# Two layers of cross attention and feed-forward on eight cores: another order of the loads, the bias lines on SyncE's queue, shorter pieces, new orders and PSUM homes

## Chip, cores and metric

One Trainium2 chip, eight cores. Each core computes one row of the batch with the same program; nothing is exchanged between cores. The metric is the device time in microseconds of the slowest core, the median of several runs.

## What is computed

`x` is (8, 512, 256), the context (8, 64, 256). Each row of the batch passes through four blocks, each with a layer norm ahead of it and a residual behind it:

```python
# layer 0, attention: 16 heads of 16, keys and values from the context
q, k, v = x @ wq, ctx @ wk, ctx @ wv
scores = q @ k.T + rel_bias[bucket(key - query)]     # a table of 32 buckets x 16 heads
x = x + (softmax(scores) @ v) @ wo
# layer 0, feed-forward: 8 experts, the best one for each token
logits = xt @ router_w + router_b
y = max(softmax(logits)) * (xt @ expert_w[idx] + expert_b[idx])
# layer 1, attention with biases, no relative positions
# layer 1, feed-forward with ternary weights and a low-rank side path
scale = clip(mean(abs(w), axis=1), 1e-5); tern = clip(round(w / scale), -1, 1)
h = relu(x @ (tern_fc * scale).T + gate * side(x)) ** 2
y = h @ (tern_proj * scale).T
```

## The kernel before

The 512 tokens are four tiles of 128 partitions, worked on in two halves (`CH = 2`): piece `c = 0` is tiles 2 and 3, `c = 1` is tiles 0 and 1. Only the second half meets a position bias that differs from token to token (`biased`, L173).

The program is written as pieces by name. Each engine has a list of pieces and halves in the order in which it runs them (`PROGRAMS`, L109): `m0/1` is the piece `m0` of half 1. An engine works its list strictly in order and waits within a piece for semaphores. Each product has one or more of the eight PSUM banks as its home (`HOMES`, L92), a digit for each bank; `turn` (L141) counts how often TensorE's list has used the bank before, and `free` makes the piece wait until that earlier use is read out.

Names that matter. Loads on SyncE: `ls` (side weights `u`, `vfb`), `lx` (input), `lq0`, `lk0` (first query and key weights), `lc` (context), `le` (expert weights, 2 MB), `lp` and `lf` (projection and hidden weights, 1 MB each), `lv0`, `lv1` (value and output weights), `lb`, `lk1`, `lr`. ScalarE issues the loads of all constants and of the bias table.

Bias: `bl` on TensorE multiplies a one-hot table with the bias table into lines (one for each distance), ScalarE and VectorE copy them out (float32 and bf16), and ScalarE stores them to memory (`line_store`, L536, three DMAs, 21 KB). SyncE reads them back with a shift for each key: `bm` into `bmax` (L377, 320 KB) and `bt` into `bst` (L385, 640 KB); both wait for the store.

First attention: `x0` transposes the normalised input, `q0` the queries, `ka0` and `va0` keys and values, `kb0` on GpSimd masks the keys by head. `m0` makes scores in bf16 from which VectorE takes maxima, `t0` transposes these. `s0` makes the scores in float32 and for the second half adds `bst` (L1186, 16 passes), `z0` subtracts the maxima, ScalarE exponentiates, `w0` and `v0` are the sums and the weighted values, `d0` transposes the sums, `r0` spreads their inverses, `o0` is the output product with the residual behind it on VectorE. Layer 1 has the same with 1.

Experts: `x1` transposes, ScalarE and VectorE split into high and low fp16 parts, `g` is the router, `h` and `b` the chosen bias, `ea0` to `eb3` the eight experts in pairs for the two tiles of a half, six passes each. ScalarE gates the first four and GpSimd adds them (`e0`, `e1` on POOL), VectorE adds the others (`e2`, `e3`). `es`, `et`, `we` scale and split the expert weights. `st`, `tf`, `tw`, `tg`, `tx` make the ternary weights; SyncE transposes them by DMA.

Last block: `x3`, the side path `l`, hidden pieces `c0` to `c3`, output pieces `pa`, `pb` and their ends `ya`, `yb`, then the stores.

## Time and profile before

| | |
|---|---|
| median of 3 runs | 138.46 us (137.94 to 138.52) |
| span of the profiled execution, slowest core | 136.7 us |
| spans of the eight cores | 131.7 to 136.7 us |
| TensorE busy | 100.3 us, 73% |
| VectorE busy | 82.2 us, 60% |
| ScalarE, GpSimd busy | 66.0 us, 44.1 us |
| moved by DMA | 10.47 MB |

The span runs from the first to the last instruction of the core; the measured time also holds what lies around it. Some sizes from the page's list of DMA issues: `ew` 2048 KB, `wp` and `wfc` 1024 each, each `wvo` 512, each half of `x` 256, `wq` and `wk` 256 each, constants 233.5, `u` 64, `ctx` 64, `vfb` 17, each half of `bst` 320, `bmax` 256 and 64. The time is not one engine's: the page shows TensorE's busy share change between 0 and 9 tenths over the span, so the views that go by time (chain, timeline, stretches) say more than the totals.

### The profile page before, as it was taken

The page shows a single profiled execution, that of the slowest core. Times are in us where ns is not written, and L with a number is a line of the kernel's source. Part 1 is how long each engine was busy: PE and PEld are TensorE (multiplying, and loading weights), DVE is VectorE, ACT ScalarE, POOL GpSimd, SP SyncE. Part 2 cuts the span into 40 slices and gives each one's busy share as a digit, 9 for nine tenths or more (in the row PEclk, how much of TensorE's full clock was granted, in tenths as well). Part 3 has the DMA queues.
Part 4 walks back from the last instruction along what each step waited for, and adds up shares of the span by engine and source line. Part 5 has one row for each costly group of instructions (what it writes and reads, how often), then busy time and mean ns, then how long its engine had stood idle before and what let it go on. Part 6 is the DMA issues. An engine that isn't in the chain of part 4 may idle for free.

```text
span 136.7 us, 2125 instructions; the slowest of 8 cores (131.7 to 136.7 us)
## 1 busy us (share of the span) xinstructions
PE 100.3 (73%) x726; PEld 65.9 (48%) x726; DVE 82.2 (60%) x203; ACT 66.0 (48%) x147; POOL 44.1 (32%) x65
## 2 busy tenths in 40 slices
PE   0507868720698958999792999789397947999990
PEld 0407545310674645454340345564344835887870
DVE  0149074800008797789999969897804775357782
ACT  3000598533819999685620000345686011799700
POOL 8522600000000020209999440500082030279530
PEclk9999999996589999999999689999999996899999
DMA  3999539998600000000003860003003000000004
GB/s 100 181 278 294 188 94 182 302 234 243 242 2 2 0 5 0 0 0 0 0 5 66 190 128 0 0 5 70 7 8 73 0 0 0 5 0 0 5 0 153
DMA packets 9070, 10.47 MB, mean 77 GB/s; under 512 B 6428, under 2 KB 7364, under 8 KB 8676
## 3 DMA queue, kind: packets, MB, share of 16 engines
q1 hardware_dynamic: 8148, 10.07, 28.5%
q10 hardware_dynamic: 912, 0.26, 0.9%
q8 instruction: 6, 0.10, 0.3%
q14 instruction: 4, 0.03, 0.1%
HBM read 8.48 MB, written 0.55 MB: 66 GB/s over the span
## 4 chain that ended last, share of the span: by engine, by line
PE 29%; DVE 21%; DMA 21%; ACT 18%; issue 4%; SPq 2%; POOL 2%; ACTq 1%; DVEq 0%; POOLq 0%
PE ps L1054 12%; DMA bst<-bias_lines 11%; DMA bias_lines<-lines 7%; ACT prob L585 5%; PE ps L1186 4%; DMA x<-x 3%; PE ps L1371 3%; ACT wfc_s L666 3%; PE ps L1372 3%; DVE tpn L980 2%; DVE x L928 2%; ACT prob L686 2%; PE ps L1111 2%; DVE ewl L808 2%; ACT ewh L613 2%
## 5 line engine op out<-in xcount | busy, mean ns | idle before, releaser
L450 POOL TENSOR_TENSOR rstd<-ve,neghalf 128x2 f32<-128x2 f32 x8 | 5.6, 695 | 56.4 <-DVE ve L827 56.4
L1054 PE MATMUL ps<-ewh,xh 128*128 128x512 f16 x32 | 12.9, 404 | 4.2 <-DVEq L921 2.7
L553 ACT ACTIVATE xT<-ps 128x512 f32<-128x512 f32 x4 | 2.4, 597 | 24.9 <-PE ps L1111 24.9
L1054 PE MATMUL ps<-ewl,xh 128*128 128x512 f16 x32 | 12.8, 401 | 0.0
L1054 PE MATMUL ps<-ewh,xl 128*128 128x512 f16 x32 | 12.7, 398 | 0.0
L859 DVE TENSOR_REDUCE mx<-ps 128x8 bf16<-128x512 f32 x16 | 10.0, 684 | 3.1 <-PE ps L1054 3.1
L517 POOL TENSOR_TENSOR ew_s<-prob 128x512 f32<-128x512 f32 x7 | 8.4, 1212 | 7.0 <-ACT prob L686 6.9
L1186 PE MATMUL ps<-bst,con_s 128*128 128x160 f32 x16 | 5.0, 480 | 7.2 <-DMA bst<-bias_lines 7.2
L585 ACT ACTIVATE prob<-ps 128x512 f32<-128x512 f32 x16 | 8.3, 603 | 3.3 <-PE ps L1199 3.3
L1011 DVE TENSOR_TENSOR rl<-ew_s,rh 128x512 f16<-128x512 f32 x8 | 7.0, 897 | 4.6 <-POOL ew_s L517 4.6
L1111 PE MATMUL ps<-con_s,xn 128*128 128x128 f32 x32 | 6.2, 335 | 3.8 <-DVE xn L834 3.8
L750 DVE COPY vb<-ps 64x128 f32<-64x128 f32 x2 | 0.6, 288 | 13.8 <-PE ps L1076 13.8
L1351 PE MATMUL ps<-xh,tfc 128*128 128x256 f16 x32 | 8.2, 282 | 0.0
L1352 PE MATMUL ps<-xl,tfc 128*128 128x256 f16 x32 | 8.2, 282 | 0.0
L821 DVE BATCH_NORM_STATS2 st<-x 128x6 f32<-128x256 f32 x8 | 3.0, 418 | 8.5 <-DMA x<-x 8.2
L1186 PEld LDWEIGHTS ps<-bst,con_s 128*128 128x128 f32 x16 | 4.1, 279 | 7.9 <-DMA bst<-bias_lines 7.6
L1054 PEld LDWEIGHTS ps<-ewh,xh 128*128 128x128 f16 x32 | 3.2, 100 | 9.5 <-issue 3.8
L1054 PE MATMUL ps<-wvo_s,att 128*128 128x256 f32 x32 | 7.4, 380 | 0.0
L1371 PE MATMUL ps<-tpj,rh 128*128 128x256 bf16 x32 | 7.1, 273 | 0.3 <-DVE rl L1011 0.3
L1111 PEld LDWEIGHTS ps<-con_s,xn 128*128 128x128 f32 x32 | 4.8, 177 | 5.1 <-issue 4.5
L928 DVE SCALAR_TENSOR_TENSOR x<-ps,gse,x 128x256 f32<-128x256 f32 x16 | 6.7, 477 | 0.8 <-PE ps L1054 0.6
L1372 PE MATMUL ps<-tpj,rl 128*128 128x256 bf16 x32 | 7.1, 273 | 0.0
(183 smaller groups left out, 265.1 us busy)
## 6 DMA issues: line engine op xcount, KB each, us to landing
ew_s<-ew SPq DMA_DIRECT2D x1, 2048.0 KB, 13.3
wp_s<-wp SPq DMA_DIRECT2D x1, 1024.0 KB, 7.5
wfc_s<-wfc SPq DMA_DIRECT2D x1, 1024.0 KB, 13.6
wvo_s<-wvo SPq DMA_DIRECT2D x2, 512.0 KB, 10.0
bst<-bias_lines SPq DMA_DIRECT2D x2, 320.0 KB, 13.8
x<-x SPq DMA_DIRECT2D x2, 256.0 KB, 5.8
wkq_s<-wkq SPq DMA_DIRECT2D x1, 512.0 KB, 15.5
out<-x SPq DMA_DIRECT2D x4, 128.0 KB, 1.8
```

The lines of the kernel that those rows point to most:

```text
L517: pool.tensor_tensor(sq[:, ms, cols(c)], relu[:, ms, cols(c)], relu[:, ms, cols(c)], ALU.mult).then_inc(sq_ready[j][c], 1)
L585: act.activation(prob[l][:].rearrange("p (m r) t -> p m r t", m=KT)[:, :, r, cols(c)], psum(f"s{l}", c, r)[:].rearrange("p (m t) -> p m t" ...
L859: dve.tensor_reduce(dst, src, X, ALU.max).then_inc(emptied(f"m{l}", c, k)[0], 1)
L928: return dve.scalar_tensor_tensor(xs[2][:, i], psum(expert_piece(ep, ii), c)[:, h * D:(h + 1) * D], gse[:, i, e:e + 1], xs[2][:, i], ALU.m ...
L1011: dve.tensor_tensor(rl[:, ms, cols(c)], sq[:, ms, cols(c)], rh[:, ms, cols(c)], ALU.subtract).then_inc(rl_ready[j][c], 1)
L1054: last = pe.matmul(dst, lhsT, rhs, start=n == 0, stop=n == len(terms) - 1)
L1111: last = pe.transpose(psum(name, c)[:, k * W + ii * P:k * W + (ii + 1) * P], xn[n][:, first_tile(c) + ii, k * P:(k + 1) * P], ident)
L1186: pe.matmul(psum(f"s{l}", c, r)[:, m * W:m * W + TB], ident, bst[:, :, m * PJ + r], start=False, stop=False, skip_group_check=True)
L1351: pe.matmul(dst, tfc[:, m, k], xh[3][:, k, cols(c)], start=k == 0, stop=False)
L1352: pe.matmul(dst, tfc[:, m, k], xl[3][:, k, cols(c)], start=False, stop=False)
L1371: pe.matmul(psum(name, c)[:, 0:D], rh[:, m, cs_], tpj[:, :, m], start=m == 0, stop=False)
L1372: last = pe.matmul(psum(name, c)[:, 0:D], rl[:, m, cs_], tpj[:, :, m], start=False, stop=m == FT - 1)
```

## The change

- The constants are loaded in two parts: the one-hot table's 32 used rows by ScalarE at once, the rest by SyncE. The context, the constants and the first half of `x` are SyncE's first loads; the expert weights come in two loads with a semaphore each.
- The bias lines are stored by SyncE (`bs`), behind the loads of the experts, `wp` and `wvo0`; `lf` is issued next, then `bm` and `bt`. ScalarE and VectorE only copy the lines.
- Pieces are cut: one maximum product and one maximum each (`m00` to `m13`), one exponential each (`z00` to `z13`), one tile of output (`oa`, `ob`), one tile of normalisation (`n0b`, `n0c`), the bias products apart (`sb`), the float32 queries apart (`p1`), the router's choice in three (`g`, `oh`, `gs`), masked keys in two (`k00`, `k10`), row sums, rounding and the conversion in parts, the output of the last block in four pieces for each tile (`pa0` to `pb3`).
- All five orders and all homes are new.

The diff, its core:

```diff
 
 HOMES = {}
 for _text in """
-    ea0 7 4 | eb0 0 6 | ea1 3 1 | eb1 1 5 | m0 0417 4063 | c0 5 3 | c1 5 5 | c2 7 0 | c3 7 1 | pa 6 7 | pb 2 2 | bl 7
-    x0 3 6 | q0 2 0 | t0 5 3 | s0 2376 0416 | w0 7 0 | d0 3 0 | v0 3 3 | x1 1 6 | h 5 3 | x2 7 6 | q1 2 6 | t1 7 1
-    s1 1540 7341 | w1 5 0 | d1 4 1 | v1 6 3 | x3 4 3 | l 6 2 | ka0 7 | va0 2 | sa 4 | g0 5 | f0 2 | ka1 2 | r0 7 0
-    o0 26 56 | g 6 3 | g1 4 | b 5 4 | ea2 4 0 | eb2 0 7 | ea3 6 2 | eb3 5 5 | f1 3 | m1 7132 3276 | va1 0 | r1 0 6
-    o1 03 47 | sr 0
+    bl 7 | sa 4 | ka0 2 | x0 1 6 | q0 2 0 | m00 3 5 | m01 4 6 | m02 2 2 | m03 1 7 | t0 6 5 | s0 2715 3624 | g0 2
+    w0 3 5 | va0 1 | d0 3 4 | f0 0 | v0 1 6 | r0 7 2 | oa0 0 6 | ob0 7 5 | ka1 3 | x1 7 7 | eb0 1 4 | ea1 6 6
+    g 0 4 | ea0 4 3 | eb1 1 7 | h 3 7 | eb2 5 4 | b 0 5 | ea2 2 7 | ea3 1 1 | eb3 3 6 | g1 7 | x2 2 2 | va1 5
+    q1 4 1 | m10 7 3 | m11 6 4 | m12 3 7 | m13 6 6 | s1 4032 0713 | t1 6 2 | f1 0 | v1 2 6 | w1 6 3 | d1 5 3
...
 
 PROGRAMS = {
     "sp": """
-        ls/0 lx/0 lq0/0 lx/1 lc/0 lk0/0 le/0 bm/0 lp/0 lf/0 bt/0 lv0/0 lb/0 lk1/0 lr/0 tf/0 lv1/0 tw/0 tx/0 tg/0
-        tu/0 ya/0 yb/0 ya/1 yb/1
+        lc/0 lo/0 lx/0 ls/0 lk0/0 lx/1 lq0/0 le0/0 le1/0 lp/0 lv0/0 bs/0 lf/0 bm/0 bt/0 lb/0 lk1/0 lr/0 lv1/0 tf/0
+        tg/0 tw/0 tu/0 tx/0 ya/0 yb/0 ya/1 yb/1
     """,
     "pool": """
-        n0a/0 n0a/1 kb0/0 n1a/0 n1a/1 kb1/0 e0/0 e1/0 e0/1 e1/1 n2a/0 n2b/0 n2b/1 n2a/1 ub/0 n3a/0 n3a/1 c2/0
-        c1/0 c3/0 c0/0 c0/1 c2/1 c1/1 ya/0 yb/0
+        n0a/0 n0a/1 k00/0 k10/0 n1a/0 k11/0 n1a/1 e0/0 e1/0 e0/1 k01/0 e1/1 n2a/0 n2a/1 ub/0 ua/0 n2b/0 n2b/1 n3a/0
+        n3a/1 c0/0 c1/0 c2/0 c3/0 c0/1 c1/1 c2/1 ya/0 yb/0
     """,
     "act": """
-        bl/0 x0/0 x0/1 k0/0 q0/0 es/0 et/0 t0/0 q0/1 z0/0 st/0 t0/1 w0/0 z0/1 d0/0 v0/0 we0/0 w0/1 we1/0 v0/1
-        we2/0 d0/1 tf/0 x1/0 tw/0 we3/0 g/0 x1/1 e1/0 e0/0 g/1 h/0 e1/1 h/1 e0/1 x2/0 q1/0 x2/1 q1/1 t1/0 z1/0
-        t1/1 z1/1 w1/0 v1/0 w1/1 d1/0 d1/1 v1/1 x3/0 l/0 x3/1 c2/0 c1/0 l/1 c3/0 c0/0 c0/1 c2/1 c1/1 c3/1
+        bl/0 k0/0 x0/0 q0/0 es/0 x0/1 et/0 t0/0 z01/0 z03/0 z00/0 z02/0 q0/1 sp/0 w0/0 sf0/0 d0/0 sf1/0 v0/0 t0/1
+        we0/0 z02/1 z00/1 z01/1 z03/1 we1/0 we2/0 w0/1 x1/0 d0/1 tf0/0 v0/1 we3/0 tw0/0 tf1/0 g/0 tf2/0 e0/0 tf3/0
+        x1/1 h/0 e1/0 g/1 h/1 e0/1 e1/1 x2/0 q1/0 x2/1 p1/0 q1/1 t1/0 p1/1 z10/0 z12/0 z13/0 z11/0 tw1/0 w1/0 t1/1
+        z10/1 z11/1 d1/0 z12/1 z13/1 v1/0 w1/1 d1/1 v1/1 x3/0 l/0 c0/0 x3/1 c1/0 c2/0 l/1 c3/0 c0/1 c3/1 c1/1 c2/1
     """,
     "dve": """
-        n0a/0 bl/0 n0a/1 k0/0 sa/0 n0b/0 n0b/1 ka0/0 q0/0 m0/0 a0/0 q0/1 m0/1 g0/0 va0/0 d0/0 f0/0 st/0 r0/0
-        we0/0 d0/1 o0/0 n1a/0 r0/1 n1b/0 we1/0 x1/0 o0/1 a1/0 n1a/1 n1b/1 g/0 x1/1 ka1/0 g/1 we2/0 tw/0 we3/0
-        tf/0 tx/0 b/0 e2/0 e3/0 n2a/0 b/1 e2/1 n2b/0 e3/1 n2a/1 va1/0 n2b/1 g1/0 m1/0 tg/0 m1/1 f1/0 d1/0 d1/1
-        r1/0 r1/1 o1/0 n3a/0 o1/1 n3b/0 n3a/1 x3/0 n3b/1 l/0 x3/1 sr/0 c2/0 l/1 c1/0 c3/0 c0/0 c0/1 c1/1 c2/1
-        c3/1 yb/0 ya/0 ya/1 yb/1
+        n0a/0 bl/0 sa/0 n0b/0 n0c/0 n0a/1 ka0/0 k0/0 q0/0 n0b/1 m02/0 n0c/1 m01/0 m00/0 m03/0 a0/0 va0/0 q0/1 g0/0
+        d0/0 m01/1 m02/1 m00/1 m03/1 f0/0 st/0 r0/0 we0/0 oa0/0 ob0/0 n1a/0 n1b/0 n1c/0 ka1/0 d0/1 x1/0 a1/0 we1/0
+        g/0 r0/1 g1/0 we2/0 oh/0 ob0/1 oa0/1 n1a/1 gs/0 n1b/1 n1c/1 x1/1 we3/0 g/1 oh/1 gs/1 tf/0 b/0 e2/0 e3/0 n2a/0
+        b/1 n2b/0 e2/1 n2c/0 e3/1 n2a/1 n2b/1 n2c/1 va1/0 m11/0 m12/0 m10/0 m13/0 f1/0 m13/1 tg/0 m10/1 m11/1 m12/1
+        tw/0 tx/0 d1/0 r1/0 oa1/0 ob1/0 d1/1 n3a/0 n3b/0 n3c/0 r1/1 x3/0 oa1/1 ob1/1 l/0 n3a/1 n3b/1 n3c/1 c0/0 sr/0
+        x3/1 c1/0 l/1 c2/0 c3/0 c0/1 c3/1 c1/1 ya/0 c2/1 yb/0 ya/1 yb/1
     """,
     "pe": """
-        bl/0 sa/0 ka0/0 x0/0 x0/1 q0/0 m0/0 q0/1 t0/0 s0/0 z0/0 m0/1 g0/0 w0/0 s0/1 t0/1 va0/0 z0/1 d0/0 f0/0
-        v0/0 w0/1 r0/0 v0/1 d0/1 o0/0 ka1/0 r0/1 x1/0 o0/1 eb0/0 ea1/0 g/0 ea0/0 x1/1 eb1/0 h/0 g/1 ea0/1 eb0/1
-        ea1/1 eb1/1 h/1 eb2/0 b/0 ea2/0 ea3/0 eb3/0 eb2/1 b/1 ea2/1 ea3/1 eb3/1 g1/0 x2/0 va1/0 q1/0 x2/1 m1/0
-        q1/1 s1/0 t1/0 m1/1 z1/0 f1/0 t1/1 s1/1 z1/1 v1/0 w1/0 w1/1 d1/0 v1/1 d1/1 r1/0 r1/1 o1/0 o1/1 sr/0 x3/0
-        l/0 x3/1 c2/0 c1/0 l/1 c3/0 c0/0 c0/1 c2/1 c1/1 c3/1 pb/0 pa/0 yb/0 ya/0 pa/1 ya/1 pb/1 yb/1
+        bl/0 sa/0 ka0/0 x0/0 q0/0 m00/0 m02/0 m01/0 m03/0 x0/1 t0/0 s0/0 z0/0 q0/1 g0/0 va0/0 w0/0 v0/0 d0/0 f0/0
+        m01/1 m02/1 m03/1 m00/1 s0/1 r0/0 t0/1 sb/1 z0/1 oa0/0 ob0/0 ka1/0 w0/1 x1/0 d0/1 v0/1 g1/0 g/0 r0/1 ea0/0
+        ob0/1 oa0/1 eb0/0 ea2/0 eb2/0 x1/1 h/0 eb1/0 ea1/0 g/1 ea0/1 b/0 h/1 eb0/1 ea1/1 ea3/0 eb1/1 eb3/0 ea2/1 b/1
+        eb2/1 ea3/1 eb3/1 x2/0 va1/0 q1/0 m11/0 x2/1 m10/0 m12/0 m13/0 f1/0 q1/1 t1/0 s1/0 z1/0 m13/1 m10/1 m12/1
+        m11/1 w1/0 t1/1 s1/1 z1/1 d1/0 v1/0 r1/0 w1/1 oa1/0 ob1/0 d1/1 v1/1 r1/1 x3/0 oa1/1 ob1/1 l/0 sr/0 c0/0 c1/0
+        x3/1 c2/0 c3/0 l/1 pb0/0 c0/1 c3/1 pb1/0 c1/1 pa0/0 pb2/0 c2/1 pa1/0 pa2/0 pb3/0 pa0/1 pa3/0 pb0/1 pa1/1
+        pb1/1 pa2/1 pa3/1 pb2/1 pb3/1
     """,
 }
...
                         sp.dma_start(dst, src).then_inc(sem_, 16)
                 return piece
 
+            def line_store(c):
+                sp.wait_ge(lines16_ready, 1)
+                sp.dma_start(ld16.rearrange("(a p) h -> p a h", p=JL), lines16[:]).then_inc(lines_stored, 16)
+                sp.wait_ge(lines32_ready, 1)
+                for half in range(2):
+                    sp.dma_start(ld32[half].rearrange("(a p) n -> p a n", p=JL), lines32[:, :, half]).then_inc(lines_stored, 16)
...
             run("sp", dict(
                 lx=lambda c: load(ld_x[c], (xs[0][:, tiles(c)], x[:, tiles(c)]))(c),
                 lc=load(ld_ctx, (ctx_s[:], ctxT)), lq0=load(ld_wq0, (wq0_s[:], wq0)), lk0=load(ld_wk0, (wk0_s[:], wk0)),
+                lo=load(ld_con, (con_s[:, ONEHOT:CW], con[:, ONEHOT:CW])), bs=line_store,
+                **{f"le{k}": load(ld_moe[k], (ew_s[:, k], ew[:, k])) for k in range(KT)},
                 lk1=load(ld_wkq1, (wkq1_s[:], wkq1)),
                 lv0=load(ld_wvo[0], (wvo_s[0][:], wvo[0])), lv1=load(ld_wvo[1], (wvo_s[1][:], wvo[1])),
-                lr=load(ld_rt, (eb_s[:], eb3r)), le=load(ld_moe, (ew_s[:], ew)), lb=load(ld_b, (bvo_s[:], bvo)),
+                lr=load(ld_rt, (eb_s[:], eb3r)), lb=load(ld_b, (bvo_s[:], bvo)),
                 lp=load(ld_wp, (wp_s[:], wp)), lf=load(ld_fc, (wfc_s[:], wfc)), ls=load(ld_side, (u_s[:], u), (vfb_s[:], vfb)),
                 bm=bias_keys, bt=bias_tokens, tf=ternary_in(0), tg=ternary_in(1), tw=ternary_out(0), tx=ternary_out(1),
...
-            act.dma_start(con_s[:], con).then_inc(ld_con, 16)
+            act.dma_start(con_s[0:NB, table], con[0:NB, table]).then_inc(ld_table, 16)
             act.dma_start(rel_s[:], rel).then_inc(ld_rel, 16)
 
...
-            def line_store(c):
+            def line_copy(c):
 
                 act.wait_ge(*filled("bl", c))
                 act.activation(lines32[:], psum("bl", c)[0:JL, 0:2 * H].rearrange("p (a n h) -> p a h n", a=2, h=2),
                                ACT.Copy).then_inc(lines32_ready, 1)
-                act.wait_ge(lines16_ready, 1)
-                act.dma_start(ld16.rearrange("(a p) h -> p a h", p=JL), lines16[:]).then_inc(lines_stored, 16)
-                act.wait_ge(lines32_ready, 1)
-                act.sem_inc(freed[HOMES["bl", c][0]], 1)
-                for half in range(2):
-                    act.dma_start(ld32[half].rearrange("(a p) n -> p a n", p=JL), lines32[:, :, half]).then_inc(lines_stored, 16)
-
             def high_x(n):
                 def piece(c):
                     src = psum(f"x{n}", c)[:].rearrange("p (k t) -> p k t", k=KT)
...
-                        for m in range(KT):
-                            ins = act.activation(q32[l][:, m, cols(c)], src[:, m], ACT.Identity, bias=bq_s[:, m:m + 1])
-                        ins.then_inc(emptied(f"q{l}", c)[0], 1)
-                return piece
+                return piece
+
+            def whole_queries(c):
+                act.wait_ge(*filled("q1", c))
+                src = psum("q1", c)[:].rearrange("p (k t) -> p k t", k=KT)
+                for m in range(KT):
+                    ins = act.activation(q32[1][:, m, cols(c)], src[:, m], ACT.Identity, bias=bq_s[:, m:m + 1])
+                ins.then_inc(q32_ready[1], 1)
+                act.wait_ge(q16_ready[1], c + 1)
+                act.wait_ge(q32_ready[1], c + 1)
+                act.sem_inc(emptied("q1", c)[0], 1)
 
...
                 act.activation(ohT[:, cols(c)], psum("h", c)[0:E, 0:W], ACT.Copy).then_inc(emptied("h", c)[0], 1)
 
-            def row_sums(c):
+            def proj_sums(c):
 
                 act.wait_ge(ld_wp, 16)
                 for k in range(KT):
-                    act.activation(flat(tfn[:])[:, 0:F], wp_s[:, k], ACT.Abs, accum_out=spj[:, k:k + 1]).then_inc(abs_sums, 1)
-                    act.wait_ge(abs_sums, k + 1)
-                act.wait_ge(ld_fc, 16)
-                for m in range(FT):
-                    act.activation(tfn[:, 0], wfc_s[:, m], ACT.Abs, accum_out=sfc[:, m:m + 1]).then_inc(abs_sums, 1)
-                    act.wait_ge(abs_sums, KT + m + 1)
-
-            def rounded_in(c):
-
-                act.wait_ge(inverses_set, 1)
-                act.wait_ge(abs_sums, KT + FT)
-                for m in range(FT):
-                    act.activation(wfc_s[:, m], wfc_s[:, m], ACT.Identity, scale=sfcr[:, m:m + 1],
-                                   bias=magic[:]).then_inc(fc_rounded, 1)
-
-            def rounded_out(c):
...
                 return piece
 
-            def max_scores(l):
-
-                def piece(c):
-                    free(f"m{l}", c)
-                    if c == 0:
-                        pe.wait_ge(kbh_ready[l], KT)
+            def max_scores(l, k):
+
+                def piece(c):
+                    (ii, m), name = divmod(k, KT), f"m{l}{k}"
+                    i = first_tile(c) + ii
+                    free(name, c)
+                    pe.wait_ge(kbh_ready[l][m], 1)
                     if l == 0:
                         pe.wait_ge(*emptied("q0", c))
                     else:
                         pe.wait_ge(q16_ready[l], c + 1)
+                    terms = [(q16[l][:, m, i * P:(i + 1) * P], kbh[l][:, m])]
                     if biased(l, c):
                         pe.wait_ge(identb_ready, 1)
                         pe.wait_ge(bmax_loaded, 32)
-                    for ii in range(I):
-                        i = first_tile(c) + ii
-                        for m in range(KT):
-                            k = ii * KT + m
-                            if k:
-                                free(f"m{l}", c, k)
-                            terms = [(q16[l][:, m, i * P:(i + 1) * P], kbh[l][:, m])]
-                            if biased(l, c):
-                                terms.append((identb[:], bmax[:, i, :, m * 2 * PJ:(m + 1) * 2 * PJ]))
-                            products(psum(f"m{l}", c, k)[:], terms).then_inc(filled(f"m{l}", c, k)[0], 1)
...
                     if l == 0:
                         pe.wait_ge(q32_ready[l], c + 1)
                     else:
-                        pe.wait_ge(*emptied("q1", c))
+                        pe.wait_ge(q32_ready[1], c + 1)
                     for m in range(KT):
                         for r in range(PJ):
                             rows = slice(32 * r, 32 * r + 32)
                             pe.matmul(psum(f"s{l}", c, r)[:, m * W:(m + 1) * W], kbs[l][rows, m].rearrange("p h s -> p (h s)"),
                                       q32[l][rows, m, cols(c)], start=m == 0, stop=False, skip_group_check=True)
-                    if biased(l, c):
-                        pe.wait_ge(bst_loaded, 32)
-                        for m in range(KT):
-                            for r in range(PJ):
-                                pe.matmul(psum(f"s{l}", c, r)[:, m * W:m * W + TB], ident, bst[:, :, m * PJ + r],
-                                          start=False, stop=False, skip_group_check=True)
-                return piece
+                return piece
+
+            def score_bias(c):
+                pe.wait_ge(bst_loaded, 32)
+                for m in range(KT):
+                    for r in range(PJ):
...
+                    pe.wait_ge(rl_ready[j][c], 1)
+                    for m in range(2 * j, 2 * j + 2):
                         pe.matmul(psum(name, c)[:, 0:D], rh[:, m, cs_], tpj[:, :, m], start=m == 0, stop=False)
                         last = pe.matmul(psum(name, c)[:, 0:D], rl[:, m, cs_], tpj[:, :, m], start=False, stop=m == FT - 1)
-                    if ms[-1] == FT - 1:
+                    if j == FT // 2 - 1:
                         last.then_inc(filled(name, c)[0], 1)
                 return piece
 
             run("pe", dict(
                 **scales(0), **scales(1), bl=bias_lines,
                 ka0=keys(0), ka1=keys(1), va0=values(0), va1=values(1), q0=queries(0), q1=queries(1),
-                m0=max_scores(0), m1=max_scores(1), t0=max_transposed(0), t1=max_transposed(1),
-                s0=scores(0), s1=scores(1), z0=less_maxima(0), z1=less_maxima(1),
+                **{f"m{l}{k}": max_scores(l, k) for l in range(2) for k in range(I * KT)}, t0=max_transposed(0), t1=max_transposed(1),
+                s0=scores(0), s1=scores(1), sb=score_bias, z0=less_maxima(0), z1=less_maxima(1),
                 v0=weighted(0), v1=weighted(1), w0=sums(0), w1=sums(1), d0=sums_transposed(0), d1=sums_transposed(1),
-                r0=inverses(0), r1=inverses(1), o0=outputs(0), o1=outputs(1), g=router, h=onehots, b=chosen_bias,
+                r0=inverses(0), r1=inverses(1), **{f"o{'ab'[ii]}{l}": outputs(l, ii) for l in range(2) for ii in range(I)}, g=router, h=onehots, b=chosen_bias,
                 **{expert_piece(ep, ii): experts(ep, ii) for ep in range(4) for ii in range(I)},
                 sa=side_in, sr=out_scales, l=side,
```

## Rows read from the trace of the kernel before

**Rows 1.** The chain of waits: start us, us, engine, tile and line, of the first half.
```profile
9.00 8.93 DMA bias_lines<-lines
...
20.30 15.03 DMA bst<-bias_lines
35.37 5.00 PE ps L1186 x16
...
41.06 0.35 PE ps L1199 x5
...
54.32 4.35 PE ps L1054 x30
```

**Rows 2.** The timeline of SyncE's queue: start us, us of the issue, tile.
```profile
4.01 0.43 SPq L374 DMA_DIRECT2D ew_s<-ew  x1
17.95 0.80 SPq L383 DMA_DIRECT2D bmax<-bias_lines  x2
```

**Rows 3.** The page's DMA issues: tile, size, us from issue to landing.
```profile
ew_s<-ew SPq DMA_DIRECT2D x1, 2048.0 KB, 13.3
...
wfc_s<-wfc SPq DMA_DIRECT2D x1, 1024.0 KB, 13.6
```

**Rows 4.** The tile wvo_s up to 40 us: its issue, and its time to landing.
```profile
L374 SPq DMA_DIRECT2D wvo_s<-wvo x1: 682/682/682, 21.5 to 21.5; - x1
...
DMA to landing us min/median/max: 14.9/14.9/14.9
```

**Rows 5.** Core 4: the bias products L1186 (ns min/median/max, first and last start), its span.
```profile
L1186 PE MATMUL ps<-bst,con_s x16: 467/470/642, 31.9 to 36.5; 128*128 128x160 f32 x16
...
core 4: 131.7 us, clock 0.961
```

**Rows 6.** Stretches of 4 us: length, busy of PE, PEld, DVE, ACT, POOL, PEclk, DMA share, GB/s.
```profile
4.00:8.00 4.00, 1.75 (x8) 1.67 (x8) 1.28 (x6) 0.20 (x1) 1.48 (x4) 1.00 0.85 162
...
16.00:20.00 4.00, 2.29 (x11) 1.10 (x10) 2.20 (x4) 3.21 (x4) 0.01 (x1) 1.00 0.23 52
...
24.00:28.00 4.00, 3.24 (x38) 1.54 (x37) 2.86 (x6) 2.56 (x5) 0.00 (x0) 1.00 1.01 305
...
36.00:40.00 4.00, 4.00 (x16) 3.59 (x15) 0.00 (x0) 1.19 (x6) 0.00 (x0) 0.70 0.11 40
```

**Rows 7.** The timeline of VectorE: start us, us, line, operation, tiles, count.
```profile
23.89 1.29 DVE L859 TENSOR_REDUCE mx<-ps 128x8 bf16<-128x512 f32 x2 [0.80 <-PE ps L1054]
...
67.14 1.75 DVE L980 TENSOR_SCALAR tpn<-wp_s 128x1024 bf16<-128x1024 int16 x1
...
92.61 0.68 DVE L980 TENSOR_SCALAR tfn<-wfc_s 128x1024 bf16<-128x1024 int16 x1
```

**Rows 8.** The timeline of TensorE: the first output product of layer 0.
```profile
46.51 1.89 PE L1054 MATMUL ps<-wvo_s,att 128*128 128x256 f32 x8
```

**Rows 9.** The chain of waits, second half.
```profile
89.22 0.67 PE ps L1111 x4
...
103.12 1.00 PE ps L1216 x16
...
106.41 0.88 PE ps L1054 x4
...
109.46 0.43 DVE x L886
...
111.59 0.68 PE ps L1111 x4
...
117.67 0.85 ACT prob L686 x2
...
133.54 0.43 DVE x L1020
```

**Rows 10.** Two long stretches, columns as in rows 6.
```profile
53.00:86.00 33.00, 28.76 (x152) 13.19 (x151) 29.06 (x62) 12.60 (x32) 17.73 (x13) 0.95 0.19 40
89.00:134.00 45.00, 37.70 (x334) 28.25 (x334) 28.01 (x65) 23.47 (x54) 15.55 (x28) 0.96 0.08 16
```

173 lines of the change are left out of this document (99 added, 74 removed).

## The prediction

> **What bounds the kernel now.** I read the chain of waits first, then the DMA queue, then stretches of a few microseconds. The chain begins as a DMA story: the bias lines leave at 9.0 us and are stored 8.93 us later, their read-back `bst` goes out at 20.3 and lands at 35.3, and only then come the 16 passes of the bias products L1186, which end at 40.4 [rows 1]. The reader should see two things. First, TensorE has nothing to do ahead of L1186 and its granted clock falls: 0.70 on average in 36 to 40 us, so these passes run partly at the lower of the two levels, 1.2 GHz [rows 6]. Second, SyncE issues nothing between the expert weights at 4.0 us and the read-back of `bmax` at 17.95 us, because the read-back waits for the store and the other weights are queued behind it [rows 2]; the queue runs dry, 52 GB/s in 16 to 20 us against 305 in 24 to 28 us [rows 6]. That this wait carries into the end shows on another core: on core 4 the bias products start at 31.9 instead of 35.4, and its span is 131.7 instead of 136.7 us [rows 5]. From 53 us on no single wait rules: in 53 to 86 us TensorE is busy 28.8 and VectorE 29.1 of 33 us, in 89 to 134 us TensorE 37.7 of 45 [rows 10], with holes where both halves of the tokens wait for each other.
>
> **The change, part by part.** The sum is made against the profiled span of 136.7 us and carried over to the median of 138.46, 1.8 us above it, as a difference.
>
> *1. Loads and bias lines.* Sizes are those of the page's DMA list. The weights `ew` issued at 4.0 landed after 13.3 us, at 17.3 [rows 2, 3]. In the changed kernel the same loads less 86 KB of table come first, so about 16.9. Then, without a hole, `wp` and `wvo0` (1.57 MB), the store of the lines, `wfc` (1.05), `bmax` (0.33) and `bst` (0.66). All of them went on SyncE's queue in issue order, and the store, which had a queue of its own, now stands behind 1.57 MB more. For a rate I take the old second half: `bmax`, `wp`, `wfc`, `bst` and `wvo0`, 3.6 MB, were issued from 17.95 on, and `wvo0` landed at 21.5 + 14.9 = 36.4 [rows 2, 4]; less the 0.2 MB moved before 20 us that is 3.4 MB in 16.4 us, 210 GB/s. So: `wvo0` 24.4, store 24.7, `wfc` 29.7, `bmax` 31.3, `bst` 34.4. Bounds: 305 GB/s gives 26.6 and 28.8; the 162 GB/s of 4 to 8 us [rows 6] gives 35.1 and 39.2. I keep 210, the nearest in mix and place. The trace doesn't show the store in this queue; I give it 0.3 us, its other bound being the 8.93 us that it took [rows 1], and no gain is possible since it was not there before.
> Rows first: the store was issued around 9 us and landed at 17.93, 0.6 us after `ew` [rows 1, 2, 3], although it was 21 KB. The Trainium skill, page "DMA: Bandwidth & Descriptors", section "Queues, rings and completion order", says that an engine alternates between the queues it has work for and takes each ring's descriptors in order; by it the store loses its turns beside the weights and waits for all of them, which agrees with the order I assume. The page's Specifications also say that pieces under 512 B cost a read-modify-write; the lines are stored in such pieces, and by that rule the ring might stand for some of those 8.93 us, which is the rival below.
> TensorE then has to make the four biased maximum products, `s0/1`, `r0/0` and `t0/1` ahead of the bias products, which now are `sb/1`. VectorE's four maxima alone are 2.6 us (two took 1.29 [rows 7]); with the products at the lower clock I allow 4.0 us from `bmax`: `sb/1` starts at 35.3, when `bst` (34.4) is there as well. From L1186 to the end of `z0/1` it took 35.37 to 41.41 [rows 1], with 0.9 us of `t0/1` and `va0/0` in between that are now ahead; so `z0/1` ends at 40.5 instead of 41.4. **-0.9 us.** What started earlier on the input tile (`ctx`, the constants and `x` first) is worth nothing here: everything of the first half ends before `bmax` lands.
>
> *2. From there to the first expert product.* Before, `w0/0`'s inverses, `v0/0`, `r0/0` and both `w`, `v` of the second half stood between `z0/1` and `o0/0`, which ran from 46.51 [rows 8]; the first expert product was at 54.32 [rows 1], 7.8 us later. Now the first half's sums, inverses and even `r0/0` are done while the queue is still delivering, and `oa0/0` comes right behind `z0/1`. ACT's row sums of `wfc` (after 29.7) lie ahead of `d0/0` and `v0/0` in its order, but are through before 40. If the same 7.8 us follow, the first expert product is at 48.3: 6.0 ahead, **5.1 more than step 1.** This is the largest term and rests on one measured chain.
>
> *3. Experts.* VectorE is busy 29.1 of 33 us [rows 10]. Two conversions `tw`, `tx` leave this stretch; they take 1.75 us each while GpSimd adds the shares, against 0.68 for the same form at 92.6 us [rows 7]. The first row shows the price here, the second the price at the new place, ahead of `d1/0`. Split pieces (`oh`, `gs`, `n1b`, `n1c`) let VectorE fill GpSimd's rsqrt, but `oa0/1`, `ob0/1` and one more `we` move in; I charge 0.7. **-2.8 us.** (The skill's page "SBUF — State Buffer" calls the port pair of VectorE and GpSimd an exclusive lock; that 1.75 against 0.68 agrees. By it the moved conversions might still meet a GpSimd instruction and cost up to 1.1 each; nobody waits for them there.)
>
> *4. Second attention up to the hidden layer.* Before, `v1/1` (1.00 us [rows 9]), `d1/1` and `r1/1` ran ahead of `o1/0` at 106.4; now only `w1/1` does. With their waits that is 2.4 us. Then `n3b/0` stood behind both residuals of the second half, 109.46 to 111.05 [rows 9]; now `n3` and `x3/0` of the first half are ahead of them, 1.6 us. **-4.0 us** in `x3/0` (111.59) and the first hidden activation (117.67 [rows 9]). ACT's `tw1` between `z1/0` and `w1/0` is hidden by TensorE's sums.
>
> *5. End.* From the first hidden activation to the last product it took 117.67 to 133.54, 15.9 us [rows 9], the output products coming last in one block. They are now cut in eight and put between the hidden ones, but ACT stands about 1 us for `x3/1`, and the work of TensorE after that point is larger since it begins sooner. I get 16.6: **+0.7 us.**
>
> *6. What such sums miss.* By them TensorE has its 37.7 us in 41 us, 92% busy; the densest long stretch shown is 87% [rows 10]. At 87% it would be 43.3. I put in half of the difference, **+1.2 us.**
>
> Sum: -0.9 - 5.1 - 2.8 - 4.0 + 0.7 + 1.2 = -10.9. Hence 138.46 - 10.9 = 127.5 us. The new bank homes I cost at nothing: each `free` waits on an earlier piece of the same bank, and the pieces I followed (`s0/1` behind `m01/1` and `m02/1`) are freed by maxima that are due anyway.
>
> **Rivals.** *The orders give it back.* VectorE is the bound of the experts' stretch and whatever takes the place of `tw` and `tx` beside GpSimd's shares is slowed as they were (+3.5), and of step 4 half stays (+2.0): 133.0 us. For it speaks that VectorE has 88% there [rows 10]; against it that work really leaves. *The ring stands for the small stores.* If the 8.93 us [rows 1] are the store's own and not the weights', everything behind it on SyncE's queue is that much later: 127.5 + 8.9 = 136.4. Against it: the store landed just after `ew`, so the weights alone can explain its time. *The slower end*: the same place, with the weights ahead at 162 GB/s: `bmax` at 35.1 + 8.9 = 44.0, 12.7 late, 140.2 us. It decides from `bmax` landing at 42.2, where the 10.9 are used up. *The bias arrives as in the bound of 305 GB/s*: 4.7 earlier, 122.8. *The change doesn't do what it says*: the read-back is hardly earlier and TensorE isn't free to use it, 138.5.
>
> **Chances.** Forecast with its DMA bounds, 122 to 131: 0.58. Orders give back, about 133: 0.20. Ring stands, 136.4: 0.09. Slower end, 140.2: 0.08. No effect: 0.05. The range from 122 to 135.5 leaves out the last three and little else. A measurement of this kernel tells 0.5% from no change; faster 0.87, within 0.5% 0.05, slower 0.08.
>
> **What would show it.** Right: no hole in GB/s around 16 to 20 us; store landed near 24.7, `bmax` near 31, `sb/1` starting near 35; first expert product near 48; `x2/1` near 80; first hidden activation near 104. Wrong: a stretch of low GB/s behind the store; `m01/1` waiting on `bmax` past 36; VectorE full from 50 to 80 us with TensorE idle on it; ACT's row sums of `wfc` ending the wait of `r0/0`.

## The result, and the profile after

The changed kernel takes 128.44 us (median of 4 runs, 128.41 to 128.56) against 138.2 us for the kernel before beside it: ratio 0.930 [0.924, 0.936]. On another chip, as the control below, it came out at 0.930 [0.923, 0.936] again. The forecast was 127.5. Some executions of any kernel run in a slower state, with lower granted clocks on one die or both; ratios here leave them out. The profiled execution has a span of 126.7 us on core 0, its slowest (136.7 before).

First, how far each stage moved. The table holds starts read off the timelines of TensorE and ScalarE, in us: the slowest core, and in brackets the median over the eight cores of the profiled execution.

| | before | after | moved | forecast |
|---|---|---|---|---|
| start of the bias products | 35.4 (34.9) | 35.7 (35.2) | +0.3 (+0.3) | -0.1 |
| first expert product | 54.3 (54.1) | 48.7 (48.3) | -5.6 (-5.8) | -6.0 |
| last query products of layer 1 | 90.7 (89.1) | 82.2 (81.7) | -8.5 (-7.4) | -8.8 |
| first hidden activation | 117.7 (115.9) | 107.0 (105.8) | -10.7 (-10.1) | -12.8 |
| end of the products | 133.5 (131.7) | 123.6 (122.4) | -9.9 (-9.3) | -12.1 |

The forecast column is the running sum of its steps; its last step, an allowance of 1.2 us for what such sums miss, makes -10.9. So the total is near, and no step of the table is off by more than 2 us. But the first row holds by luck, for a wrong reason, and the experts' step is near on core 0 only, by luck too; both are taken up below.

The timeline of SyncE's queue after, core 0 (start us, us of the issue, tile):

```profile
5.93 0.71 SPq L382 DMA_DIRECT2D wvo_s<-wvo  x1
7.60 0.35 SPq L387 DMA_DIRECT2D bias_lines<-lines  x1
...
9.79 1.36 SPq L382 DMA_DIRECT2D wfc_s<-wfc  x1
22.12 0.81 SPq L398 DMA_DIRECT2D bmax<-bias_lines  x2
22.97 1.15 SPq L405 DMA_DIRECT2D bst<-bias_lines  x2
```

The tiles bmax and wvo_s after, from issue to landing; below them the page's line for `bst`, and stretches of 4 us (length, busy of PE, PEld, DVE, ACT, POOL, PEclk, DMA share, GB/s):

```profile
DMA to landing us min/median/max: 3.6/3.7/3.9
```

```profile
DMA to landing us min/median/max: 9.0/12.3/15.6
```

```profile
bst<-bias_lines SPq DMA_DIRECT2D x2, 320.0 KB, 6.3
```

```profile
12.00:16.00 4.00, 3.25 (x8) 2.02 (x6) 0.08 (x1) 0.71 (x2) 1.70 (x2) 1.00 1.01 320
16.00:20.00 4.00, 2.88 (x8) 1.24 (x8) 3.05 (x6) 2.04 (x3) 0.00 (x0) 1.00 1.03 307
20.00:24.00 4.00, 3.17 (x27) 2.08 (x28) 0.92 (x4) 2.90 (x5) 0.00 (x0) 1.00 0.98 297
24.00:28.00 4.00, 4.00 (x21) 2.69 (x22) 0.00 (x0) 2.39 (x6) 0.00 (x0) 1.00 0.91 173
```

The reader should see that the old hole of 52 GB/s in 16 to 20 us [rows 6] is gone and that the queue moves 297 to 320 GB/s, the forecast's other bound; it falls to 173 only where the read-backs `bmax` and `bst` are under way. `wvo0` lands at 5.93 + 15.6 = 21.5 us, SyncE gets past its wait for the store at 22.12, the maxima land by 22.5 + 3.6 = 26.1 and the bias table at about 30. The forecast had 24.7, 31.3 and 34.4: the data are 4 to 5 us earlier than it said, and still the bias products start where it said. The timeline of TensorE on core 0 shows why; below it are the same products in the kernel before, on core 0 too:

```profile
11.50 3.75 PE L1086 MATMUL ps<-xT,wq_s 128*128 128x256 f32 x8 [0.78 <-ACT xT L566]
16.75 1.86 PE L1086 MATMUL ps<-kbh,q 128*128 128x512 bf16 x4 [1.50 <-DVE q L875]
...
21.13 2.09 PE L1206 MATMUL ps<-q,kbs 32*128 32x256 f32 x16
...
23.58 3.75 PE L1086 MATMUL ps<-xT,wq_s 128*128 128x256 f32 x8
...
30.75 0.41 PE L1268 MATMUL ps<-con_s,den 128*128 128x128 f32 x2 [0.85 <-ACT den L619]
...
31.63 0.38 PE L1086 MATMUL ps<-bmax,identb 128*128 128x512 bf16 x1 [0.16 <-issue]
...
34.01 1.15 PE L1206 MATMUL ps<-q,kbs 32*128 32x256 f32 x16 [0.71 <-issue]
...
35.69 4.83 PE L1214 MATMUL ps<-bst,con_s 128*128 128x160 f32 x16
40.45 0.40 PE L1226 MATMUL ps<-mT,selb 32*128 32x256 bf16 x8
```

```profile
14.54 1.97 PE L1054 MATMUL ps<-xT,wq_s 128*128 128x256 f32 x8
...
19.24 1.99 PE L1054 MATMUL ps<-xT,wq_s 128*128 128x256 f32 x8 [0.21 <-DVE mx L859]
...
21.50 1.15 PE L1180 MATMUL ps<-q,kbs 32*128 32x256 f32 x16
...
35.37 5.00 PE L1186 MATMUL ps<-bst,con_s 128*128 128x160 f32 x16 [7.17 <-DMA bst<-bias_lines]
```

No wait in the first list is for a DMA. TensorE itself is late: `q0/0` and `q0/1` take 3.75 us each and the scores `s0/0` 2.09, where the same forms took 1.97, 1.99 and 1.15 in the kernel before on this core and take 1.15 here from 34 us on. Those are the times that these forms take at the lower of the clock's two levels, 1.2 GHz (the scores take 1.90 in 88 to 92 us, where the granted clock reads 0.58), although the granted clock in the rows of 12 to 24 us reads 1.00. The other cores of the kernel before lie between: their `q0/0` takes 2.2 to 3.6 us, but their `q0/1` 2.0 on six of the seven; in the changed kernel `q0/0` takes 3.75 on all eight and `q0/1` 2.3 to 3.8. Before, the same engine stood 7.17 us for `bst` just ahead of the bias products, so slow products there cost nothing; now they are the path.

In 53 to 86 us TensorE is busy 30.65 of 33 us, against 28.76 before [rows 10], and VectorE 25.42 against 29.06. The stretch is the same but the work in it is not quite, since the changed kernel is 5.6 us ahead there; in 47.4 to 80.4 us it is 30.59 and 26.21:

```profile
53.00:86.00 33.00, 30.65 (x178) 16.42 (x177) 25.42 (x71) 14.42 (x38) 13.76 (x14) 1.00 0.05 9
```

The second attention on core 0, where a hole of 1.2 us is followed by products at 1.2 GHz (the row below has a granted clock of 0.58), and the same products on core 2, whose clock reads 1.00 in these 4 us:

```profile
87.27 0.82 PE L1086 MATMUL ps<-kbh,q 128*128 128x512 bf16 x3 [1.20 <-ACT prob L604]
88.41 1.78 PE L1256 MATMUL ps<-prob,con_s 128*32 128x256 f32 x16 [0.32 <-issue]
...
90.45 1.90 PE L1206 MATMUL ps<-q,kbs 32*128 32x256 f32 x16
...
94.43 0.63 PE L1278 MATMUL ps<-con_s,rdx 128*128 128x128 f32 x4 [0.49 <-ACT rdx L660]
...
100.81 0.63 PE L1278 MATMUL ps<-con_s,rdx 128*128 128x128 f32 x4 [0.93 <-ACT rdx L660]
101.66 0.67 PE L1143 MATMUL ps<-con_s,xn 128*128 128x128 f32 x4 [0.22 <-DVE xn L862]
```

```profile
88.00:92.00 4.00, 3.69 (x35) 2.18 (x38) 2.93 (x5) 2.03 (x4) 3.86 (x13) 0.58 0.47 91
```

```profile
87.48 1.07 PE L1256 MATMUL ps<-prob,con_s 128*32 128x256 f32 x16 [0.31 <-issue]
...
89.23 1.15 PE L1206 MATMUL ps<-q,kbs 32*128 32x256 f32 x16
```

`x3/0` now waits 0.22 us for its normalised tile, where it waited 1.28 before; it starts at 101.66, 9.9 us earlier than in [rows 9]. The hole of 1.2 us stands on all eight cores, but the clock falls behind it on three only (0, 6 and 7): from the last query products to the first hidden activation these take 24.8 us and the other five 23.7.

### The profile page after: what moved, and what is told of

Read it like the earlier page. It is cut to its first block and busy times, and to the rows that moved or that the text cites. A ratio compares the mean times of both kernels' runs of the same rounds, so it can differ in the third digit from the quotient of the medians.

```text
span 126.7 us, 2171 instructions; the slowest of 8 cores (124.3 to 126.7 us)
## 1 busy us (share of the span) xinstructions
PE 104.3 (82%) x724; PEld 67.5 (53%) x726; DVE 75.5 (60%) x203; ACT 66.8 (53%) x147; POOL 43.4 (34%) x65
## 5 line engine op out<-in xcount | busy, mean ns | idle before, releaser
L1086 PE MATMUL ps<-ewh,xh 128*128 128x512 f16 x32 | 12.1, 379 | 0.0
L1086 PE MATMUL ps<-ewh,xl 128*128 128x512 f16 x32 | 12.1, 379 | 0.0
L1086 PE MATMUL ps<-ewl,xh 128*128 128x512 f16 x32 | 12.1, 379 | 0.0
L537 POOL TENSOR_TENSOR ew_s<-prob 128x512 f32<-128x512 f32 x7 | 9.1, 1301 | 4.2 <-ACT prob L711 4.2
L862 DVE TENSOR_SCALAR xn<-x,mv,rstd 128x256 f32<-128x256 f32 x16 | 6.0, 410 | 4.1 <-POOL rstd L467 4.0
L1086 PE MATMUL ps<-xT,wq_s 128*128 128x256 f32 x16 | 7.5, 651 | 0.8 <-ACT xT L566 0.8
L1043 DVE TENSOR_TENSOR rl<-ew_s,rh 128x512 f16<-128x512 f32 x8 | 5.5, 691 | 3.9 <-POOL ew_s L537 3.7
L1086 PE MATMUL ps<-kbh,q 128*128 128x512 bf16 x14 | 5.2, 450 | 2.9 <-DVE q L875 1.5
L711 ACT ACTIVATE prob<-ps,cs 128x256 f32<-128x256 f32 x16 | 6.7, 468 | 1.7 <-PE ps L1379 1.7
L1086 PEld LDWEIGHTS ps<-wvo_s,att 128*128 128x128 f32 x32 | 5.7, 189 | 2.3 <-issue 1.7
## 6 DMA issues: line engine op xcount, KB each, us to landing
wfc_s<-wfc SPq DMA_DIRECT2D x1, 1024.0 KB, 14.5
```

The lines of the kernel that those rows point to most:

```text
L537: pool.tensor_tensor(sq[:, ms, cols(c)], relu[:, ms, cols(c)], relu[:, ms, cols(c)], ALU.mult).then_inc(sq_ready[j][c], 1)
L711: ins = act.activation(relu[:, m, cols(c)], psum(name, c)[:, h * W:(h + 1) * W], ACT.Relu, scale=cs[:, m:m + 1])
L862: dve.tensor_scalar(xn[n][:, i], xs[n][:, i], mv[n][:, i, 0:1], rstd[n][:, i:i + 1], ALU.subtract, ALU.mult).then_inc(xn_ready[n], 1)
L1086: last = pe.matmul(dst, lhsT, rhs, start=n == 0, stop=n == len(terms) - 1)
```

## The experiments

The theory after the result had three parts: the new loads bring the bias in time, the new orders turn that into time, and what now limits the first 40 us is TensorE's own slow start. The rivals are that the loads alone carry the gain, or that the orders alone do. Each kernel was also profiled, and "stage" below is a median over its eight cores, as in brackets in the table. They ran on three chips in groups of four (e1, e2, e3, e5; e6 to e9; the control with e10 to e12), where the kernel before takes 139.9, 139.9 and 138.5 us; so ratios are compared across groups, not times, and ratios that lie 0.01 apart in two groups aren't told apart.

### The loads alone

The kernel before, with the changed kernel's SyncE order and store, and the table's columns first:

```diff
-        ls/0 lx/0 lq0/0 lx/1 lc/0 lk0/0 le/0 bm/0 lp/0 lf/0 bt/0 lv0/0 lb/0 lk1/0 lr/0 tf/0 lv1/0 tw/0 tx/0 tg/0
+        lc/0 lo/0 lx/0 ls/0 lk0/0 lx/1 lq0/0 le/0 lp/0 lv0/0 bs/0 lf/0 bm/0 bt/0 lb/0 lk1/0 lr/0 lv1/0 tf/0
...
-                act.dma_start(ld16.rearrange("(a p) h -> p a h", p=JL), lines16[:]).then_inc(lines_stored, 16)
```

> The kernel before, with nothing changed but the loads: the one-hot table's 32 rows by ScalarE, context, constants and the first half of x first, the bias lines stored by SyncE behind wvo0, wfc, then the read-back. Old orders, old pieces, old homes. Theory A (the DMA is what bounds the old order; in the changed kernel bst landed at 29.9 and TensorE was simply not there yet): bst lands near 30, and since the old order has done all its other work by 28.1 us, the bias products start near 30.3 instead of 35.4; they also run at the upper clock level. Span about 5 us less, time about 133. Theory B (as the prediction had it: bmax later, all of it worth 0.9 us, the orders do the rest): time about 137.5. The old order needs bmax before 23.2, so it may pay up to 3 us there for its landing at 26.1, which Theory A bounds at 2 us more: 133 to 135.

Measured: 137.94 us, ratio 0.984 [0.972, 0.996]. TensorE's timeline on core 2:

```profile
28.79 0.59 PE L1060 MATMUL ps<-kbh,q 128*128 128x512 bf16 x1 [4.63 <-DMA bmax<-bias_lines]
...
35.34 4.88 PE L1192 MATMUL ps<-bst,con_s 128*128 128x160 f32 x16
```

The time is near the second theory's. The bias products start at 33.7 (stage) instead of 34.9, and from there to the end of the span it takes 100.5 us, as before (100.0). The old order asks for the maxima early and stands 4.63 us for them with the sums of the first half queued behind; and on this core the eight products behind that wait start 0.43 us apart, where in the kernel before they stood 0.22 apart on core 0. The first theory left both out. Loads alone are worth 1.2 us at their own stage and no more at the end.

### The orders alone

The changed kernel with the loads, the table load and ScalarE's store of the kernel before:

```diff
-        lc/0 lo/0 lx/0 ls/0 lk0/0 lx/1 lq0/0 le0/0 le1/0 lp/0 lv0/0 bs/0 lf/0 bm/0 bt/0 lb/0 lk1/0 lr/0 lv1/0 tf/0
+        ls/0 lx/0 lq0/0 lx/1 lc/0 lk0/0 le0/0 le1/0 bm/0 lp/0 lf/0 bt/0 lv0/0 lb/0 lk1/0 lr/0 lv1/0 tf/0
...
+                act.dma_start(ld16.rearrange("(a p) h -> p a h", p=JL), lines16[:]).then_inc(lines_stored, 16)
```

> The changed kernel with the loads and the store of the bias lines as before (constants whole and the store by ScalarE, the read-back ahead of wp and wfc). New orders, pieces and homes. Theory A (the new orders stand on wfc and wp as much as on the bias): wfc lands near 33 instead of 24.3, so ScalarE's row sums, d0/0 and r0/0 come about 5 us later, bst at 35.3, the bias products start at 38 to 39 instead of 35.7; time about 131.5. Theory B (the bias products wait for bst alone): they start at 35.7 as now and the time stays at 128.4 to 129.

Measured: 138.62 us, ratio 0.994 [0.988, 1.000]. Both expectations missed. TensorE's timeline on core 1:

```profile
37.23 1.12 PE L1112 MATMUL ps<-wvo_s,ctx_s 128*64 128x128 f32 x8 [8.87 <-DMA wvo_s<-wvo]
```

The new order puts the value products `va0/0` ahead of all that needs the bias, and they need `wvo0`, which the old queue carries behind the bias table. TensorE stands 8.87 us, the bias products start at 46.2 instead of 35.2. But from their start to the end it takes 89.9 us, exactly what the changed kernel takes (89.9). So the 10 us behind the start of the bias products are those of the new pieces, orders and homes, which were changed together, and the loads are the condition for them. One more kernel moves only that load forward in the old list:

```diff
-        ls/0 lx/0 lq0/0 lx/1 lc/0 lk0/0 le0/0 le1/0 bm/0 lp/0 lf/0 bt/0 lv0/0 lb/0 lk1/0 lr/0 lv1/0 tf/0
+        ls/0 lx/0 lq0/0 lx/1 lc/0 lk0/0 le0/0 le1/0 lv0/0 bm/0 lp/0 lf/0 bt/0 lb/0 lk1/0 lr/0 lv1/0 tf/0
```

> The kernel with the new orders and the old loads, in which TensorE stood at va0/0 until wvo0 landed at 37.2 and the bias products began at 46.8 us, but with the load of wvo0 moved ahead of the read-back. Theory A (it was the place of wvo0 alone, because va0/0 stands ahead of the biased products in TensorE's order): wvo0 lands near 19 to 20, va0/0 no longer waits, the bias products start where bst lands, 36 to 38, and the time is 129 to 131. Theory B (wfc at 33 and behind it ScalarE's row sums, d0/0 and r0/0 hold the products as well): they start at 39 to 41 and the time is 132 to 134.

Measured: 132.18 us, ratio 0.946 [0.941, 0.951]; bias products at 38.0, again 89.9 to the end. TensorE's timeline on core 0:

```profile
33.55 0.41 PE L1272 MATMUL ps<-con_s,den 128*128 128x128 f32 x2 [2.58 <-ACT den L623]
```

Here ScalarE's sums over the late `wp` hold the softmax sums for 2.58 us. The start is that of the first theory, the sum in the way is that of the second, whose start was 39 to 41. One load moved gives most of the gain (0.994 to 0.946); the rest of the new queue gives the last step to 0.930, and no run says which part of it.

### TensorE's slow start

Idle products (on zeros, with no reader) are put into TensorE's order through the kernel's own table, to keep it busy up to the slow products:

```diff
-FILL = {}
+FILL = {('sa', 0): 3, ('q0', 0): 3, ('m00', 0): 6, ('t0', 0): 4}
```

> The changed kernel with 16 products of zeros more on TensorE: 3 ahead of sa, 3 ahead of q0/0, 6 ahead of m00/0, 4 ahead of t0/0, all where it stood idle. Theory A (TensorE's passes up to 27 us take twice as long as later ones, 0.47 us against 0.24 for the same f32 form, because it stands idle in between, though the granted clock reads 1.00; and this lateness, not the landing of bst at 29.9, sets the start of the bias products at 35.7): q0/0's passes take 0.24 us, z0/0 is 3 to 4 us earlier, the bias products start between 30 and 32, time about 123.5 to 125. Theory B (the start is set by ScalarE's sums of wp and wfc or by the data): q0/0 gets faster but the bias products start within 1 us of 35.7, time 127.5 to 128.5. Theory C (the passes are slow for another reason, such as the memory traffic beside them): they stay at 0.47 us and the time rises by up to 1 us.

Measured: ratio 0.902 [0.886, 0.918]. The bias products start at 33.4, 1.8 us earlier, and the stages behind them are unchanged (89.9). That lies between the first two theories: `q0/0` still takes 2.3 to 3.6 us, and only `q0/1` is at 1.99 on all cores. The interval is wide; the stage is the firm number. It was tried again with more of them and with the changed kernel beside it on one chip, the latter first:

> The changed kernel again, unchanged, on the chip of the next three runs, so that they are compared with it and not with another chip's numbers. Both theories expect what was measured before: bias products from 35.2 us (median over the cores), span 125.5, ratio 0.93.

Measured: 127.90 us, ratio 0.930 [0.923, 0.936]; bias products at 34.7, then 90.0.

```diff
-FILL = {}
+FILL = {('bl', 0): 7, ('sa', 0): 5, ('q0', 0): 3, ('m00', 0): 6, ('t0', 0): 4, ('m13', 1): 4}
```

> The changed kernel with idle products more: 7 ahead of the line products bl/0, 5 ahead of sa/0, 3 ahead of q0/0, 6 ahead of m00/0, 4 ahead of t0/0 (as in e3) and 4 ahead of m13/1 (as in e5). Theory A (the first 27 us go at half rate because TensorE has had no long busy stretch, as q0/0 took 3.34 in e3 against 3.75): q0/0 falls to about 2.0, the bias products start 2.5 to 3 us earlier than in the changed kernel (32.5), and the time is 2.5 to 3 us less. Theory B (what is gained ahead of q0/1 was gained in e3, and the first stretch waits for loads): bias products at 33.4 as in e3, the time 1.6 to 1.8 us less. If the added products themselves stand in the way, the time is the changed kernel's or above.

Measured: 126.57 us, ratio 0.919 [0.914, 0.924], 1.3 us under the control, and each of its six executions is under each of the control's. The first theory's 2.5 us or more didn't come. TensorE's timeline of this kernel on core 1:

```profile
12.19 1.46 PE L1082 MATMUL ps<-zeros 128*128 128x512 bf16 x3 [0.25 <-DVE kraw L756]
13.45 1.97 PE L1086 MATMUL ps<-xT,wq_s 128*128 128x256 f32 x8
15.25 1.46 PE L1082 MATMUL ps<-zeros 128*128 128x512 bf16 x6
...
28.05 0.41 PE L1268 MATMUL ps<-con_s,den 128*128 128x128 f32 x2 [0.68 <-ACT den L619]
...
33.59 4.88 PE L1214 MATMUL ps<-bst,con_s 128*128 128x160 f32 x16 [0.45 <-DMA bst<-bias_lines]
```

Three idle products take 1.46 us ahead of `q0/0` and six take the same 1.46 us behind it: the level changed in between. `q0/0` itself took 1.97 on this core, and 2.28 to 3.58 on the other seven, with one program. Where it falls is thus not fixed by the order alone. The traffic beside the products isn't what slows them: in 15.2 to 16.8 us of this core, with the six at the upper rate, the queue moves 323 GB/s, and it moved 320 beside the slow `q0/0` of the changed kernel. From the end of `q0/0` to the bias products it now takes 17.55 to 17.68 us on seven of the eight cores, while the control's cores scatter from 18.26 to 19.33 and one has 20.47. That is the slow start behind `q0/0`, 0.7 to 2.9 us, taken out. But the idle products aren't free: `q0/0` begins at 13.2 us (median) instead of 11.7 and, though faster, ends 0.7 later, so of 1.6 us gained behind it 1.0 is left at the bias products (33.7). The four ahead of `m13/1` then cost 0.4: from the bias products to the end it is 90.4 us. The bias table is now only just in time: one core waits 0.45 us for it.

ScalarE's exponentials ahead of its sum over `wp`, which stood ahead of them:

```diff
-        bl/0 k0/0 x0/0 q0/0 es/0 x0/1 et/0 t0/0 z01/0 z03/0 z00/0 z02/0 q0/1 sp/0 w0/0 sf0/0 d0/0 sf1/0 v0/0 t0/1
+        bl/0 k0/0 x0/0 q0/0 es/0 x0/1 et/0 t0/0 z01/0 z03/0 z00/0 z02/0 q0/1 w0/0 sp/0 sf0/0 d0/0 sf1/0 v0/0 t0/1
```

> As e10, and ScalarE's exponentials w0/0 come ahead of its sum sp/0, which in the changed kernel took 27.87 to 30.2 us and held the softmax sums d0/0. Theory A (that sum sets the start of s0/1 and t0/1): d0/0 1 to 2 us earlier, the bias products another 1 us earlier than in e10, if the band maxima (landed 26.1 us in the changed kernel) and the bias table (29.9) let them. Theory B (the maxima set it: on one core of e3 the products with them waited 1.4 us): the start moves by less than 0.3 us against e10.

Measured: 126.11 us, ratio 0.915 [0.910, 0.920], the fastest version of this study. The stage came 0.9 us earlier than in the run before (32.8 against 33.7), as its first theory says, but only in small part by its mechanism: from the end of `q0/0` to the bias products the eight cores need 17.37 to 17.39 us, only 0.2 less than 17.57. Two rows of core 7:

```profile
27.00 0.44 PE L1268 MATMUL ps<-con_s,den 128*128 128x128 f32 x2
...
31.95 0.63 PE L1278 MATMUL ps<-con_s,rdx 128*128 128x128 f32 x4 [0.50 <-ACT rdx L660]
```

The wait for the softmax sums (0.68) is gone, and 0.50 comes back as a wait for their inverses, since the sum over `wp` now stands there. The other 0.7 us is that `q0/0` took about 2.0 on three cores here (1.97 to 2.04). Since its 0.5 us against e10 comes with overlapping intervals, it isn't shown that this order is better. That the idle products help is shown.

The last one reads the bias back ahead of `wp` and `wfc`, and puts the sums over these weights later on all engines; this is SyncE's line of the edit:

```diff
-        lc/0 lo/0 lx/0 ls/0 lk0/0 lx/1 lq0/0 le0/0 le1/0 lp/0 lv0/0 bs/0 lf/0 bm/0 bt/0 lb/0 lk1/0 lr/0 lv1/0 tf/0
+        lc/0 lo/0 lx/0 ls/0 lk0/0 lx/1 lq0/0 le0/0 le1/0 lv0/0 bs/0 bm/0 bt/0 lp/0 lf/0 lb/0 lk1/0 lr/0 lv1/0 tf/0
```

> As e11, and SyncE reads the two bias tables back right behind the attention's weights, ahead of the weights wp and wfc of the experts; the sums that wait for those weights (sp, sf on ScalarE, st/0, a1/0 and g1/0) are put later. Theory A (the maxima's landing holds the first half): maxima at 21 to 23 us in place of 26.1, bias table at 25 in place of 29.9, bias products from 31 to 32, 1.5 us or more less time than e11. Theory B (TensorE's own work is the bound of this stretch, the tables are there in time): no more than 0.5 us from e11, or slower, as the experts' weights land 1 to 3 us later and the later sums stand in the way of the experts.

Measured: 129.73 us, ratio 0.940 [0.933, 0.948], 1.8 us over the control. The maxima are requested at 19.08 on core 1 instead of 23.0 in the control, the bias products start at 32.3: half a microsecond before the previous one, as its second theory allows. Then the time is lost, 32.2 us from the first expert product to layer 1 instead of 28.4. ScalarE's and TensorE's timelines on core 1:

```profile
45.00 0.40 ACT L680 ACTIVATE tfn<-wfc_s 128x256 bf16<-128x256 f32 x1
...
47.15 0.60 ACT L612 ACTIVATE num<-ps 128x512 f32<-128x512 f32 x1
```

```profile
48.69 1.97 PE L1086 MATMUL ps<-wvo_s,att 128*128 128x256 f32 x8 [1.23 <-DVE att L899]
...
56.02 0.67 PE L1143 MATMUL ps<-con_s,xn 128*128 128x128 f32 x4 [1.38 <-DVE xn L862]
```

The sums over `wfc` have moved from the DMA's time into ScalarE's busiest time; `num` of the second half stands behind four of them, and TensorE waits 1.23 and then 1.38 us. Work that waits for late weights is cheap only where the engines wait for the queue anyway.

### The parts of the later stages

Four idle products ahead of `m13/1`, at the hole of 86 us (1.20 us in the row of 87.27 above):

```diff
+FILL = {('m13', 1): 4}
```

> The changed kernel with 4 products of zeros (0.86 us) ahead of m13/1, just before TensorE stands for 1.2 us at 86 us. Theory A (that hole lets the granted clock fall to 0.50 from 88.8 to 92, where w1/0, t1/1 and s1/1 take 4.0 us instead of 2.5): the clock stays at 1.00, z1/1 comes about 1.3 us earlier, time about 127.2. Theory B (the stretch is bound by ScalarE's exponentials and waits for maxima anyway): the clock stays up but nothing or under 0.4 us is gained, time 128.1 to 128.5. If the clock falls all the same, 128.4 to 129.

Measured: ratio 0.915 [0.902, 0.928]. The clock of 88 to 92 us stays at 1.00 on all eight cores (0.57 to 0.67 on three of the changed kernel). From the last query products to the hidden layer every core now takes 24.2 us, where in the changed kernel five take 23.7 and three 24.8; the span's median is 125.5 in both. So the fall of the clock costs 1.1 us on the cores where it comes, and the idle products cost 0.5 everywhere: that work in the hole keeps the clock up is shown, a gain is not. Whether the ratio is better than 0.930 can't be told.

The two conversions of `wp` put back among the experts (ScalarE's second rounding of `wp` with them; these are VectorE's lines):

```diff
-        g/0 r0/1 g1/0 we2/0 oh/0 ob0/1 oa0/1 n1a/1 gs/0 n1b/1 n1c/1 x1/1 we3/0 g/1 oh/1 gs/1 tf/0 b/0 e2/0 e3/0 n2a/0
+        g/0 r0/1 g1/0 we2/0 tw/0 oh/0 ob0/1 oa0/1 n1a/1 gs/0 n1b/1 n1c/1 x1/1 we3/0 g/1 oh/1 gs/1 tf/0 tx/0 b/0 e2/0 e3/0 n2a/0
...
-        tw/0 tx/0 d1/0 r1/0 oa1/0 ob1/0 d1/1 n3a/0 n3b/0 n3c/0 r1/1 x3/0 oa1/1 ob1/1 l/0 n3a/1 n3b/1 n3c/1 c0/0 sr/0
+        d1/0 r1/0 oa1/0 ob1/0 d1/1 n3a/0 n3b/0 n3c/0 r1/1 x3/0 oa1/1 ob1/1 l/0 n3a/1 n3b/1 n3c/1 c0/0 sr/0
```

> The changed kernel with the two conversions tw and tx of VectorE back in the experts' stretch (behind we2 and ahead of b/0, ScalarE's rounding of wp beside it). Theory A, the prediction's step 3: each takes 1.75 us beside GpSimd's sums and VectorE is the bound of the stretch: x2/1 comes 2.8 to 3.5 us later, time 131.2 to 132. Theory B (VectorE waited 2.0 us for expert products at 67.5 to 69.5 us in the changed kernel, and TensorE is the bound): x2/1 comes 0.5 to 1.5 later, time 129 to 130.

Measured: ratio 0.919 [0.912, 0.926], no higher than the changed kernel's; the experts' stretch is 29.0 us against 28.4. VectorE's timeline on core 0, and GpSimd's around it:

```profile
49.87 0.68 DVE L1012 TENSOR_SCALAR tpn<-wp_s 128x1024 bf16<-128x1024 int16 x1
...
51.05 0.17 DVE L933 TENSOR_TENSOR oh<-eq,m 128x16 f32<-128x16 f32 x1
...
60.22 1.25 DVE L933 TENSOR_TENSOR oh<-eq,m 128x16 f32<-128x16 f32 x1
...
63.33 0.68 DVE L1012 TENSOR_SCALAR tpn<-wp_s 128x1024 bf16<-128x1024 int16 x1
```

```profile
60.17 1.26 POOL L495 TENSOR_TENSOR x<-x,xT 128x512 f32<-128x512 f32 x1 [2.02 <-ACT prob L651]
...
64.55 1.28 POOL L495 TENSOR_TENSOR x<-x,num 128x512 f32<-128x512 f32 x1 [1.77 <-ACT att L651]
```

The conversion takes 0.68 us where GpSimd happens to be idle, and 1.75 where a share stands beside it [rows 7]; an `oh` of 16 columns takes 0.17 alone and 1.25 beside one. So what a VectorE instruction costs here is set by where GpSimd is at the moment, and both conversions together cost this order 0.6 us, not 3.5, since both take 0.68 on all eight cores. The Trainium skill, page "SBUF — State Buffer", section "Who interferes with whom", calls the two engines' port pair an exclusive lock held for the whole instruction; these rows agree.

The output products back in a block at the end:

```diff
-        x3/1 c2/0 c3/0 l/1 pb0/0 c0/1 c3/1 pb1/0 c1/1 pa0/0 pb2/0 c2/1 pa1/0 pa2/0 pb3/0 pa0/1 pa3/0 pb0/1 pa1/1
+        x3/1 c2/0 c3/0 l/1 c0/1 c3/1 c1/1 c2/1 pa0/0 pa1/0 pa2/0 pa3/0 pb0/0 pb1/0 pb2/0 pb3/0
```

> The changed kernel with the 16 output pieces of the last block behind all hidden pieces, as before the change. Theory A (hidden products come at ScalarE's pace of 1.4 us a piece while a piece takes TensorE 1.1 us, so the outputs between them fill its holes): from the first hidden activation to the last product 18 us instead of 15.8, time 130 to 131. Theory B, the prediction's step 5 (cutting them is worth nothing, it costs 0.7): 127.7 to 128.5.

Measured: ratio 0.929 [0.924, 0.934], as the changed kernel; from the first hidden activation to the last product 17.1 us instead of 16.6. Cutting and spreading them is worth 0.5 us at its stage, which the time doesn't resolve.

The first half's `x3/0` and its normalisation behind the second half's output products, on TensorE and VectorE (TensorE's line):

```diff
-        m11/1 w1/0 t1/1 s1/1 z1/1 d1/0 v1/0 r1/0 w1/1 oa1/0 ob1/0 d1/1 v1/1 r1/1 x3/0 oa1/1 ob1/1 l/0 sr/0 c0/0 c1/0
+        m11/1 w1/0 t1/1 s1/1 z1/1 d1/0 v1/0 r1/0 w1/1 oa1/0 ob1/0 d1/1 v1/1 r1/1 oa1/1 ob1/1 x3/0 l/0 sr/0 c0/0 c1/0
```

> The changed kernel with x3/0 and the last normalisation of the first half behind the outputs oa1/1 and ob1/1 of the second half on TensorE and VectorE, as before the change. Theory A, the prediction's step 4: the first hidden activation comes 1.6 to 2 us later and the end with it, time 130 to 130.5. Theory B (TensorE is the bound from there on and only swaps the order): the first hidden activation is 1 us later, the end within 0.5, time 128.4 to 129.

Measured: 134.86 us, ratio 0.959 [0.949, 0.969]. The hidden layer comes 4.7 us later (28.4 us behind the last query products, not 23.7). TensorE's timeline on core 2:

```profile
99.03 0.63 PE L1278 MATMUL ps<-con_s,rdx 128*128 128x128 f32 x4 [0.93 <-ACT rdx L660]
100.53 3.43 PE L1086 MATMUL ps<-wvo_s,att 128*128 128x256 f32 x8 [0.88 <-DVE att L899]
105.42 0.67 PE L1143 MATMUL ps<-con_s,xn 128*128 128x128 f32 x4 [1.45 <-DVE xn L862]
107.59 0.30 PE L1086 MATMUL ps<-xh,a3h 128*128 128x256 f16 x1 [1.50 <-DVE xl L869]
```

With `x3/0` out of the way four waits stand in a row, on core 4 as on this one (0.93, 0.88, 1.46 and 1.50 us). On cores 0 and 2 the clock falls too, to 0.70 on average in 100 to 111 us: the output products between the waits take 3.43 us instead of 1.97, and the stage takes 30.2 us instead of 28.4. Of the moves of the later stages this one costs most. But its stage is longer than that of the kernel before (26.8), so 4.7 us is the price of this piece in the new order, not what the old order lost by it.

## Why the prediction was right, and where its steps were not

*Loads and bias (step 1).* The start of the bias products was forecast at 35.3 and measured at 35.7 on core 0; two errors cancelled, by luck. The sum took 210 GB/s; the queue gave 297 to 320, so the maxima landed 5 us and the bias table over 4 us earlier than its terms say. The bound of 305 GB/s was the right value: the old second half, from which the 210 came, had the read-backs in it, and the 173 GB/s of 24 to 28 us show them to be slow; the weights ahead of them are not. The rival that drew from this a time of 122.8 assumed that TensorE would be there to use it. It was not, because the sentence "everything of the first half ends before `bmax` lands" was wrong: TensorE was still in `q0/1` at 26 us, with `q0/0`, `s0/0` and `q0/1` at half rate. It reached the first of the biased maximum products at 31.63 us, just when the sum had the maxima land (31.3), and took the 4.0 us allowed from there. With idle products the way from `q0/0` to the bias products is 17.57 us on nearly every core, up to 2.9 less than without, so that the slow start is a cause is shown by experiment. It isn't the whole: with the idle products they still start at 33.4 (e3) and 33.7 us (e10), behind TensorE's and ScalarE's other work.

*The ring.* SyncE was past its wait for the store 22.12 - 21.5 = 0.6 us behind the landing of `wvo0`, and `wfc`, queued right behind the store, landed 2.8 us behind `wvo0`, at 9.79 + 14.5 = 24.3; so the ring didn't stand. The sum had 0.3 us and a bound of 8.93. The Trainium skill, page "DMA: Bandwidth & Descriptors", section "Queues, rings and completion order", has each ring's descriptors taken in order, and the trace agrees: the store landed behind the weights ahead of it. That the engines alternate between queues, on which the prediction drew too, doesn't by itself make a small store on its own queue wait for 2 MB of weights; what the 8.93 us of the old store were made of stays open. The same page's Specifications have transfers under 512 B cost a read-modify-write; whatever that cost here is within the 0.6 us.

*To the first expert product (step 2).* -6.0 in all against -5.6 on core 0 and -5.8 as the median. Right in size: in all kernels with the new order the stage takes 13.0 to 13.2 us, with the old one 19.0 and 19.4. The timeline fits the mechanism as far as it goes (`z0/1` ends at 40.9, the first expert product follows 7.9 us later, where 7.8 was forecast), but no run takes a single move back here, in the largest term.

*Experts (step 3).* -2.8 against -2.9 on core 0 and -1.6 as the median. Core 0 was near by luck: in the kernel before it took 36.35 us from the first expert product to the last query products, with a granted clock of 0.95 in 53 to 86 us [rows 10], and the five cores whose clock stayed at 1.00 took 35.05; in the changed kernel all take 33.3 to 33.4. So at equal clock the step was too large by 1.2 us. Its working was wrong as well: 3.5 us for the two conversions was read from two instructions that met a share of GpSimd, and putting them back costs 0.6. What the other 1.0 us is made of wasn't tested; TensorE is busy 30.65 of 33 us.

*Second attention (step 4).* The step that failed most in size: -4.0 forecast, -2.2 on core 0 and -2.7 as the median. On the five cores whose clock stayed up it is -3.1 (26.8 to 23.7 us), so 0.9 us of the two terms never came, and on the three others the fallen clock takes another 1.1. Which of the two terms was short is open. For the sums and inverses (2.4 us) it speaks that TensorE now waits 0.49 and 0.93 us for `rdx` on core 0, where it waited 0.74 before; the 4.7 us of `x3/0` can't size the other term (1.6), as said there.

*Allowance (step 6).* The steps give -12.1, the spans -10.0: the allowance of 1.2 us stood for part of what steps 3 and 4 lacked. Its working has a slip: 45 us less the 4.0 of step 4 and with the 0.7 of step 5 are 41.7, not 41, and the same rule would have given 0.8.

*End (step 5).* +0.7 forecast, +0.8 measured.

*Rivals.* The orders didn't give it back, the small stores didn't stand in the ring, and the slower end (maxima past 42.2) was far off: 26.1. The rival of 305 GB/s had the landing right and the time wrong, as said.

## What to carry to other kernels

A reordered load queue and a reordered engine program are one change: here the loads alone gave 1.6% (0.4 to 2.8) and the orders alone nothing to be sure of, and both together 7%, because each order asks for its own tile first (`bmax` in the old one, `wvo0` in the new). Where a DMA wait is taken off the path, cost the engine's work ahead of it at its slow rate, since the wait used to hide it. Idle products at the start can win some of that back, but count what they delay themselves. Read a stage on several cores: here the clock fell on three of eight, other ones in each kernel, and the slowest core alone made one forecast look right and another worse than it was. Price an instruction beside GpSimd by whether a GpSimd instruction stands beside it at the place, not by one row.

## What the runs showed of the hardware

The first products of this kernel go at half rate although the granted clock in the rows reads 1.00: eight passes of `q0/0` take 3.75 us on all eight cores of the profiled run (3.74 to 3.78 in the control). In the kernel before they take 1.97 on core 0, where products had run without a gap from 10.97 us on, and 2.2 to 3.6 on the others. Only the durations of one form compared with each other show it. The Trainium skill, page "TensorE: Matmul & The Clock Gate", Part 1, warns that the trace's clock events have been seen to be unreliable; this trace agrees. The second thing is that 21 KB of small stores in SyncE's ring, behind 1.5 MB of weights, landed within 0.6 us of them. The third is that one program keeps or loses the clock behind the same hole of 1.2 us by core: it fell on three of eight cores in the changed kernel and on three others in the control, and on none of sixteen in the two kernels with idle products in the hole (e5, e10).
